# A Newton-Schulz momentum scan: error-matmul neighbours and pair rows reordered, one polynomial term and one trace sum moved to other engines

**Profile.** One profiled execution on the slowest core, in us unless ns is written; L12 is line 12 of the kernel. 1 busy time (PEld: TensorE's weight loads), 2 busy tenths in 40 slices (PEclk: granted clock), 3 DMA queues, 4 the chain that ended last, 5 costly groups with the idle time before them and its releaser, 6 DMA issues.

```text
span 1325.3 us, 28012 instructions
## 1 busy us (share of the span) xinstructions
PE 1154.4 (87%) x8768; PEld 845.0 (64%) x8768; DVE 718.2 (54%) x2414; ACT 556.5 (42%) x1612; POOL 423.9 (32%) x1543
## 2 busy tenths in 40 slices
PE   4868999988989988889889898988999999889993
PEld 2327677766777767767767676765666666655552
DVE  6495555555555556555655656544566556442224
ACT  1155454545555445545544545421444444431221
POOL 0004444444444444444444444420111111120112
PEclk9885565656566556656655656579999999879997
DMA  4005000000000000000000000005000000510112
GB/s 118 1 0 170 0 0 0 0 1 0 0 0 0 0 1 0 0 0 0 0 1 0 0 0 0 0 1 208 18 19 18 17 17 5 216 46 16 36 44 71
DMA packets 15917, 34.02 MB, mean 26 GB/s; under 512 B 6945, under 2 KB 10913, under 8 KB 14689
## 3 DMA queue, kind: packets, MB, share of 16 engines
q1 hardware_dynamic: 13760, 28.04, 6.3%
q0 software_dynamic: 2112, 5.51, 1.3%
HBM read 29.87 MB, written 5.51 MB: 27 GB/s over the span
## 4 chain that ended last, share of the span: by engine, by line
PE 80%; DVE 7%; ACT 5%; issue 4%; DMA 2%; POOL 1%; POOLq 0%; DVEq 0%; SPq 0%; ACTq 0%
PE bank L511 16%; PE spread_banks L602 6%; PE spread_banks L540 6%; PE bank L534 4%; PE bank L500 4%; PE bank L546 4%; PE bank L573 4%; PE bank L586 3%; PE bank L506 3%; DVE g_row L962 3%; PE spread_banks L491 2%; ACT s_b L1289 2%; PE spread_banks L773 2%; PE spread_banks L740 2%; PE bank L798 2%
## 5 line engine op out<-in xcount | busy, mean ns | idle before, releaser
L511 PE MATMUL bank<-outer,p_bd 128*128 128x128 f32 x448 | 134.5, 456 | 0.0
L1496 POOL TENSOR_TENSOR p_bd<-q_now,mask_b 128x128 f32<-128x128 f32 x112 | 45.4, 406 | 271.7 <-ACT q_now L1315 271.7
L540 PE MATMUL spread_banks<-g_row,block_ones 32*128 32x128 f32 x896 | 80.5, 443 | 58.5 <-DVE g_row L962 58.5
L511 PE MATMUL bank<-m_b,p_bd 128*128 128x128 f32 x456 | 117.1, 401 | 1.1 <-POOL p_bd L1496 1.1
L540 PEld LDWEIGHTS spread_banks<-g_row,block_ones 32*128 32x128 f32 x896 | 50.5, 267 | 105.3 <-DVE g_row L962 105.3
L1062 DVE TENSOR_REDUCE arena<-spread_banks 112x1 f32<-112x375 f32 x128 | 70.0, 547 | 79.3 <-PE spread_banks L602 78.6
L602 PE MATMUL spread_banks<-tables,arena 128*112 128x375 f32 x256 | 104.6, 492 | 9.3 <-ACT arena L1351 7.1
L511 PEld LDWEIGHTS bank<-outer,p_bd 128*128 128x128 f32 x448 | 109.0, 333 | 0.0
L1315 ACT ACTIVATE q_now<-q_one,cols 128x16 f32<-128x16 f32 x112 | 34.4, 307 | 159.5 <-DVE q_one L1002 159.5
L1513 POOL TENSOR_TENSOR arena<-tables,small 128x448 f32<-128x448 f32 x32 | 29.8, 932 | 218.0 <-PE spread_banks L602 177.3
L1351 ACT ACTIVATE arena<-spread_banks,arena 112x375 f32<-112x375 f32 x128 | 73.2, 579 | 60.9 <-DVE arena L1062 60.7
(11 more groups left out here) (269 smaller groups left out, 2651.9 us busy)
## 6 DMA issues: line engine op xcount, KB each, us to landing
tables<-in_w_r SPq DMA_DIRECT2D x8, 1536.0 KB, 12.2
arena<-in_ctx_t SPq DMA_DIRECT2D x8, 375.0 KB, 3.2
rows_dram<-in_c_zero SPq DMA_DIRECT2D x1, 1792.0 KB, 8.1
arena<-rows_dram POOLq DMA_DIRECT2D x14, 128.0 KB, 2.3
out_dram<-w_out POOLq DMA_DIRECT2D x14, 128.0 KB, 2.0
arena<-in_w_shared SPq DMA_DIRECT2D x1, 1536.0 KB, 6.6
mask_i<-in_mask SPq DMA_DIRECT2D x8, 187.5 KB, 3.5
arena<-in_xt SPq DMA_DIRECT2D x1, 896.0 KB, 4.8
```

Of the source, the lines that this page charges most:

```text
L511: last = mm(st_bank[:, c * P:(c + 1) * P], flat_p, m_old[:, c, :], start=False, stop=False, skip_group_check=True)
L540: last = mm(bank[c][:, 0:P], block_ones[32 * c:32 * c + ROWS, :], g_row[32 * c:32 * c + ROWS, :], start=True, stop=True)
L1496: pt(p_bd[:, :, :], spread(q_now[:, :], 2, B), mask_b[:, :, :], ALU.mult).then_inc(pbd_ready, 1)
```

**Timings so far.**

| | before |
|---|---|
| median of 3 runs | 1329.2 us (1328.63 to 1332.77) |
| the profiled execution: own time, span | 1326.91 us, 1325.3 us |
| PE busy | 1154.4 us, 87% of the span |
| DVE, ACT, POOL busy | 54%, 42%, 32% |
| chain that ended last | PE 80%, DVE 7%, ACT 5%, issue 4% |

**Task.**

```python
def newton_schulz(G):                     # a, b, c = 3.4445, -4.775, 2.0315; one pass
    X = G.T / (norm(G) + 1e-07)
    A = X @ X.T
    Bm = b * A + c * (A @ A)
    return (a * X + Bm @ X).T

def step(S, m, x, k, q, d):
    eps = d / (1.0 + d * sum(k * k))
    err = einsum('bdn,bn->bd', S, k) - x
    m = 0.9 * m + (eps * err)[..., None] * k[:, None, :]
    S = S - newton_schulz(m)
    y = einsum('bdn,bn->bd', S, q)
    return S, m, y
```

**Change tried.** In PE's stream the momentum-times-key rows (`mg_rows`, now `mk_rows`) go from the end of a step to the place behind the next step's error matmul, into a bank of their own. The turning of the pair rows is parted: x rows in par 1 behind the block sum, epsilon rows in par 0 behind y1 (POOL's `next_pair` moves from par 1 to par 0). The term of A alone, which DVE and ACT formed (`a_first`, `a_col`, `first`), becomes a second matmul accumulated into y1, with `eye_bn` as its operand, and POOL forms `ka4`. ACT combines the two parts of the trace into `nrm` before the block sum instead of after it, so that sum has one column. The table `F_NEXT` and its copies go.

```diff
+            def mk_rows(k_t, m_old):
                 for c in range(C):
-                    mm(e_bank[32 * c:32 * c + 2 * B, P + half * P:2 * P + half * P], k_t, m_old[:, c, :], start=False, ...)
+                    last = mm(y1_bank[32 * c:32 * c + 2 * B, P:2 * P], k_t, m_old[:, c, :], start=True, stop=True)
+                last.then_inc(mk_ready, 1)
...
                     last.then_inc(err_ready, 1)
+                    mk_rows(next_rows(1 - par, 2 * B), m_old)
...
-                    pe.wait_ge(mg_ready, t + 1)
-                    pe.wait_ge(gsq_ready, t + 1)
-                    mm(y1_bank[:, 0:2], block_ones[:, :], mg_gg, ...).then_inc(gg_ready, 1)
+                    pe.wait_ge(nrm_ready, t + 1)
+                    mm(y1_bank[:, 0:1], block_ones[:, :], nrm, ...).then_inc(gg_ready, 1)
+                    if par == 1:
+                        pe.wait_ge(yt_ready, i + 1)
+                        x_rows()
+                    early = 3 - par
...
-                    s_update(m_old, (0, 1, 2))
+                    s_update(m_old, range(early))
                     (Gram row matmul, L553)
-                    s_update(m_old, (3,)).then_inc(s_ready, 1)
+                    s_update(m_old, range(early, C)).then_inc(s_ready, 1)
-                    pe.wait_ge(trace_ready, t + 1)
+                    pe.wait_ge(ebn_ready, t + 1)
                     pe.wait_ge(kbd_ready, t + 1)
+                    mm(y1_bank[:, N:2 * N], flat_k, eye_bn[:, :], start=True, stop=False)
                     pe.wait_ge(gram_ready, t + 1)
-                    mm(y1_bank[:, N:2 * N], k_bd[...], gram[:, :], start=True, stop=True).then_inc(y1_ready, 1)
+                    mm(y1_bank[:, N:2 * N], flat_k, gram[:, :], start=False, stop=True).then_inc(y1_ready, 1)
-                    pe.wait_ge(mb_ready, t + 1)
-                    if par == 1:
+                    if par == 0:
                         pe.wait_ge(pair_ready, i + 2)
-                        pe.wait_ge(yt_ready, i + 1)
-                        pair_rows()
+                        eps_rows()
                     pe.wait_ge(sb_ready, LEAD + t + 1)
                     base_terms(next_rows(par, ROWS))
-                    mg_rows(next_rows(par, 2 * B), m_t[par], 1 - par)
+                    pe.wait_ge(mb_ready, t + 1)
...
DVE
-                v.tensor_tensor_reduce(junk2[:, :], gram[:, :], now[par][:, F_NEXT], NS_B, a_first, ..., a_col)
-                v.tensor_tensor_reduce(junk[:, :], y1_bank[:, N:2 * N], gram[:, :], NS_C, first, ..., y2_col)
+                v.tensor_tensor_reduce(junk[:, :], y1_bank[:, N:2 * N], gram[:, :], NS_C, ka4, ..., y2_col)
ACT
+                a(nrm, gg_col, ACT.Identity, scale=rec_t[:, F_KK], bias=mg_col).then_inc(nrm_ready, 1)
                 a(gg_row[:, :], rec_t[:, F_ROW], ACT.Copy, scale=gg_col).then_inc(ggrow_ready, 1)
-                a(trace1, bank[6][:, 0:1], ACT.Identity, scale=rec_t[:, F_TWICE], bias=trace)
-                a(trace, bank[6][:, 1:2], ACT.Relu, scale=rec_t[:, F_KK], bias=trace1)
+                a(trace, bank[6][:, 0:1], ACT.Relu, bias=trace).then_inc(trace_ready, 1)
...
-                a(a_first, rec_t[:, F_KA], ACT.Copy, scale=n2).then_inc(afirst_ready, 1)
+                a(eye_bn[:, :], eye_bc[:, :], ACT.Copy, scale=n2).then_inc(ebn_ready, 1)
+                if par == 1:
+                    move_eps(i + 1)
                 copy_s(t)
-                a(first, a_col, ACT.Copy, scale=n2).then_inc(first_ready, 1)
POOL
-                pool.wait_ge(err_ready, t + 1)
+                pool.wait_ge(mk_ready, t + 1)
                 next_record(1 - par, t + 1)
...
+                pt(ka4, n4, now[par][:, F_KA], ALU.mult).then_inc(ka4_ready, 1)
```

More of the change, by code:

```diff
@@ L116, in field @@
             return slice(at_rec[0] - n, at_rec[0])
-        F_KQ, F_COL, F_ROW, F_NEXT = field(ROWS), field(1), field(N), field(N)
+        F_KQ, F_COL, F_ROW = field(ROWS), field(1), field(N)
         F_TINY, F_KA, F_KK, F_TWICE = field(1), field(1), field(1), field(1)
         REC = at_rec[0]
+        rec_at = t_at[0]
         rec = table(L + 1, REC)
@@ L153, in decoder_kernel @@
         eye_n = sb("eye_n", [P, N])
+        eye_bc = sb("eye_bc", [P, N])
+        eye_bn = sb("eye_bn", [P, N])
         u_eye = sb("u_eye", [P, N])
@@ L162, in decoder_kernel @@
         junk = sb("junk", [P, N])
-        junk2 = sb("junk2", [P, N])
         cols = sb("cols", [P, 20])
[L165 to L168, removed]
+        (mg_col, gg_col, nrm, u_col, trace, root, n2, ka4, y2_col, n1, n4, n5, r5, dummy) = (
+            cols[:, i:i + 1] for i in range(14))
         at = [0]
@@ L228, in decoder_kernel @@
         assert at[0] <= L * BN
-        rec_flat = rec[:, :, :].rearrange("p t f -> p (t f)")
+        rec_flat = tables[:, rec_at:]
         k_t = [rec_flat[:, i * 4 * S2:(i + 1) * 4 * S2].rearrange("p (g s) -> p g s", g=4) for i in range(2)]
@@ L290, in decoder_kernel @@
         base_ready, err_ready, g_ready = sem("base_ready"), sem("err_ready"), sem("g_ready")
-        mg_ready, gsq_ready, gs_ready, gg_ready, ggrow_ready = (
-            sem("mg_ready"), sem("gsq_ready"), sem("gs_ready"), sem("gg_ready"), sem("ggrow_ready"))
+        mk_ready, mg_ready, gsq_ready, nrm_ready, gs_ready, gg_ready, ggrow_ready = (
+            sem("mk_ready"), sem("mg_ready"), sem("gsq_ready"), sem("nrm_ready"), sem("gs_ready"), sem("gg_ready"),
+            sem("ggrow_ready"))
         u_ready, eye_ready, mb_ready, ur_ready = sem("u_ready"), sem("eye_ready"), sem("mb_ready"), sem("ur_ready")
-        trace1_ready, trace_ready, root_ready, n2_ready = (
-            sem("trace1_ready"), sem("trace_ready"), sem("root_ready"), sem("n2_ready"))
-        afirst_ready, a_ready, first_ready = sem("afirst_ready"), sem("a_ready"), sem("first_ready")
+        trace_ready, root_ready, n2_ready = sem("trace_ready"), sem("root_ready"), sem("n2_ready")
+        ebn_ready, ka4_ready = sem("ebn_ready"), sem("ka4_ready")
         rowu_ready, gramu_ready, gram_ready, bd_ready = (
@@ L481, in _ @@
             e_bank, up_bank, y1_bank, st_bank = bank[4], bank[5], bank[6], bank[7]
-            eps_bank = bank[0][:, P:2 * P]
             flat_p = p_bd[:, :, :].rearrange("p n b -> p (n b)")
@@ L487, in next_rows, with eps_rows, x_rows @@
                 return now_all[par][:, 0:n] if par == 0 else now_all[par][:, B:B + n]
-            def pair_rows():
+            def eps_rows(fresh=False):
                 for c in range(C):
-                    mm(eps_bank[32 * c:32 * c + ROWS, :], eps_in[:, c, :], ident[:, :], start=True, stop=True)
+                    mm(e_bank[32 * c:32 * c + ROWS, P:2 * P], eps_in[:, c, :], ident[:, :], start=fresh, stop=fresh,
+                       skip_group_check=True)
+            def x_rows():
                 for c in range(C):
@@ L502, in base_terms @@
                 last.then_inc(base_ready, 1)
-            def mg_rows(k_t, m_old, half):
+            def mk_rows(k_t, m_old):
                 for c in range(C):
-                    mm(e_bank[32 * c:32 * c + 2 * B, P + half * P:2 * P + half * P], k_t, m_old[:, c, :], start=False, stop=False,
-                       skip_group_check=True)
+                    last = mm(y1_bank[32 * c:32 * c + 2 * B, P:2 * P], k_t, m_old[:, c, :], start=True, stop=True)
+                last.then_inc(mk_ready, 1)
             def s_update(m_old, cs):
@@ L522, in _ @@
             mm(st_bank[:, :], flat_p, zeros, start=True, stop=False, skip_group_check=True)
-            mm(e_bank[:, :], flat_p, zeros, start=True, stop=True, skip_group_check=True)
+            mm(y1_bank[:, :], flat_p, zeros, start=True, stop=True)
             pe.wait_ge(pair_ready, 1)
-            pair_rows()
+            eps_rows(fresh=True)
+            x_rows()
+            pe.wait_ge(eps_moved, 1)
             base_terms(first_kq[:, :])
@@ L542, in _ @@
                     last.then_inc(gs_ready, 1)
-                    pe.wait_ge(mg_ready, t + 1)
-                    pe.wait_ge(gsq_ready, t + 1)
-                    mm(y1_bank[:, 0:2], block_ones[:, :], mg_gg, start=True, stop=True).then_inc(gg_ready, 1)
+                    pe.wait_ge(nrm_ready, t + 1)
+                    mm(y1_bank[:, 0:1], block_ones[:, :], nrm, start=True, stop=True).then_inc(gg_ready, 1)
+                    if par == 1:
+                        pe.wait_ge(yt_ready, i + 1)
+                        x_rows()
+                    early = 3 - par
                     pe.wait_ge(pbd_ready, LEAD + t)
                     pe.wait_ge(sb_ready, LEAD + t)
-                    s_update(m_old, (0, 1, 2))
+                    s_update(m_old, range(early))
                     pe.wait_ge(eye_ready, t + 1)
                     mm(up_bank[:, 0:N], block_ones[:, :], u_eye[:, :], start=True, stop=True).then_inc(ur_ready, 1)
-                    s_update(m_old, (3,)).then_inc(s_ready, 1)
-                    pe.wait_ge(trace_ready, t + 1)
+                    s_update(m_old, range(early, C)).then_inc(s_ready, 1)
```

(64 more changed lines are left out.)

**Predicted.** PE was taken to set the pace in the scan; 17 to 28 us from shorter pairs (1301 to 1312 us) and 28 us from more 2.4 GHz time led to 1277 us, between 1220 and 1340.

**After the run.** Change in run time: +4.0%.

The changed kernel takes 1382.37 us (median of 4 runs, 1380.78 to 1383.04) against 1328.91 us before: a ratio of 1.0399, 95% interval 1.037 to 1.0428. It is 4.0% slower.

What follows compares the result with a forecast made beforehand.

Steps and rivals of the forecast that it cites:

- With the idle places filled, the 2.4 GHz level should come more often.: PE in the scan: full-clock share rises from some 15% to a quarter, winning 28 us in all.
- The way to the other side: Scan: parted pair rows break the dense stretch, full clock not granted, 1368 us; chance of slower in all 0.20.
- The work of a pair at 1.2 GHz: Scan: pair wins 1.0 plus 0.25 less 0.7 to 0.9, so 0.3 to 0.5 us; 56 pairs 17 to 28 us.
- The moved key rows: PE between error matmul and g_row: they fill the idle 0.52 us a step, winning 1.0 us a pair.
- The second y1 matmul, less the wait it fills: PE at y1: at most 0.56 us, about 0.35 where its load overlaps; half of one fills the state wait.
- Parting the pair rows: PE's epsilon and x rows: moves work, adds none; x rows shorten the way from state copy to error.
- the wait for `nrm`: At full clock only: this wait and the epsilon rows take back what the shorter DVE and ACT path wins.

**Why the prediction was wrong.**

The prediction was 1277 us, faster with a chance of 0.74; the kernel took 1382.37 us against 1328.91. The main cause is the clock of PE: before, the scan had a mean granted clock of 0.58 (150 to 850 us), that is some 16% of its time at 2.4 GHz; after, it stands at 0.50 from end to end. That is 50 of the 56 us by which the scan grew (818 us is what the old scan would have taken at 1.2 GHz alone, by the length of its pairs there, and 768.0 what it took). The part that costs most is the second y1 matmul: put alone into the kernel before, it took the clock to 0.50 and the time to 1389.31 us; taken alone out of the changed kernel, the clock came back to 0.53 and the time to 1348.42 us. All four kernels that have this matmul stay at 1.2 GHz through the whole scan, and all four that lack it leave it at least once (23, 10, 6 and 1 times). It is not the only part that costs clock: without it the changed kernel got back some 18 of the 50 us, and which of the other parts (parting, moved key rows, early trace sum) holds back the rest was not separated.

**"With the idle places filled, the 2.4 GHz level should come more often."** This step failed, and with it the result. It was read from one stretch of 5 us with PE busy all the time ahead of a rise. The kernel before already has stretches that speak against it: a rise behind 4.53 us of 5, and none behind 5.00.

```profile
540.00:545.00 5.00, 4.53 (x38) 4.09 (x38) 3.12 (x13) 3.08 (x11) 3.64 (x15) 0.50 0.00 0
545.00:550.00 5.00, 4.30 (x58) 3.12 (x50) 3.46 (x13) 2.71 (x11) 1.64 (x7) 0.90 0.00 0
...
595.00:600.00 5.00, 5.00 (x50) 4.47 (x46) 2.73 (x11) 2.66 (x9) 2.71 (x13) 0.50 0.00 0
600.00:605.00 5.00, 4.44 (x37) 3.44 (x29) 2.79 (x9) 2.51 (x9) 1.76 (x7) 0.50 0.00 0
```

The changed kernel has more such stretches (535 to 540 us: 5.00 of 5.00 us busy) and its PE is busy 668 of 700 us against 623, yet no rise follows. What came ahead of all 23 rises before was a particular run of matmuls without a gap: state update, Gram row, one y1 matmul, then the epsilon, x, base and key rows. Each part of the change that touches this run cost full-clock time when made alone: the second y1 matmul in its middle (0.58 to 0.50), the key rows taken from its end (to 0.50, one rise left), the pair rows parted (to 0.54). The Trainium skill, "TensorE: Matmul & The Clock Gate", in "Part 1: The HAM clock gate", says that a throttled clock is the default and that recent activity of the engine releases it. The trace agrees in so far as all 23 rises come behind unbroken work; but the busy share of the profile does not tell when the clock rises. Which property of the run counts was not found: eight more passes beside the epsilon rows, with the second y1 matmul still there, brought nothing back (0.50, 1403.25 us). A rival is left for the other two parts: the same run, with no gap either, is followed by a rise in 23 of the 56 pairs of the kernel before and not in the others, so the moment at which it falls may count, and each part changes the length of the pair and with it these moments. For the second y1 matmul that rival is weak: the four kernels that have it differ in the length of the pair (14.43 to 15.11 us), and not one of them has a rise.

**The way to the other side** was named in the prediction: parting the pair rows breaks the dense run, the full clock is no longer granted, 1368 us. The kind of loss was the right one (50 us by the account above, where 39 were put down); the part was not the main one. Parted alone, the kernel keeps half of the full-clock time and takes 1366.87 us; with the pair rows together again in the changed kernel, the clock still stays at 0.50 (1365.79 us). The chance given to it, with all other ways to be slower, was 0.20.

**The work of a pair at 1.2 GHz** was to fall by 0.3 to 0.5 us (its own terms give 0.35 to 0.55), from 15 us; it was 14.57 us and rose by 0.11. The 15 us were read from windows 5 us wide. Three terms:

- The moved key rows were to win 1.0 us a pair. Alone they won 0.85 (13.72 us): they fill the wait for `g_row`, as argued, and this part of the mechanism was right.
- The second y1 matmul, less the wait it fills, was to cost some 0.45 to 0.65 us. Alone it costs 0.30 (14.87 us): 0.29 in par 1, and nothing in par 0, where the wait for the state copy swallows it.
- Parting the pair rows was to cost nothing, and the wait for `nrm` nothing at this clock. The parting costs 0.28 us alone (14.85 us). The three parts add up to 14.57 - 0.85 + 0.30 + 0.28 = 14.30 us; the changed kernel has 14.68. The missing 0.38 us is where the trace shows the wait for `nrm`: from the gradient spread to the block sum 0.74 us passed in each step before, and now 0.89 and 1.00, 0.41 more in a pair. The early trace sum was not run alone, so this last term is read, not shown by an experiment; but it fits two more kernels that have it. With the pair rows together 14.57 - 0.85 + 0.30 + 0.41 gives 14.43 us, and 14.43 was measured; without the second y1 matmul 14.57 - 0.85 + 0.28 + 0.41 gives 14.41, and 14.40 was measured.

The two lines per step, from the timeline of PE. Before:

```profile
518.97 0.81 PE L540 MATMUL spread_banks<-g_row,block_ones 32*128 32x128 f32 x8 [0.56 <-DVE g_row L962]
519.71 0.59 PE L546 MATMUL bank<-cols,block_ones 128*128 128x2 f32 x2
...
525.97 0.81 PE L540 MATMUL spread_banks<-g_row,block_ones 32*128 32x128 f32 x8 [0.48 <-DVE g_row L962]
526.71 0.59 PE L546 MATMUL bank<-cols,block_ones 128*128 128x2 f32 x2
```

After:

```profile
500.91 0.81 PE L545 MATMUL spread_banks<-g_row,block_ones 32*128 32x128 f32 x8 [0.15 <-DVE g_row L970]
501.80 0.59 PE L550 MATMUL bank<-cols,block_ones 128*128 128x1 f32 x2
...
507.98 0.81 PE L545 MATMUL spread_banks<-g_row,block_ones 32*128 32x128 f32 x8
508.98 0.59 PE L550 MATMUL bank<-cols,block_ones 128*128 128x1 f32 x2 [0.19 <-ACT cols L1303]
```

**What to carry to other kernels.**

Where the granted clock moves between its levels inside the stretch that a change touches, find the run of matmuls that stands ahead of its rises, and treat every edit of that run, a short matmul put in, rows moved out, as one that can cost the full clock: here one matmul of 16 columns, put in alone, made the kernel 60 us slower: the scan grew by 65.6 us, 17 of them work (0.30 us a pair) and the other 49 clock. Take such a change in parts and read the granted clock of each; a part can win its work and lose the same in clock (moving the key rows: 47 us won, and 1325.89 us in the end against 1328.91), and only its trace tells that it worked at all. Do not add up what the parts do to the clock: the key rows moved alone left one rise, and the changed kernel without the second y1 matmul, which has the same move, has six. A wait that ACT or DVE puts between two PE operations is free only where PE has nothing of its own to do there, at the clock that PE really has.

**What was not expected of the hardware.**

A busier PE got the lower clock. With the key rows moved alone, PE was busy 667 us of 700, at a mean granted clock of 0.50; the kernel before was busy 623 us of the same 700, at 0.58. Stretches with 5.00 of 5.00 us busy are followed by 2.4 GHz in one place of the kernel before (500 to 505 us), not in another (595 to 600), and nowhere in the scan of the changed kernel.
